# Turning the first layer's keys by DMA, and asking for the variances in mid-rotation

## The diff under test

The float16 keys are laid out so that each key head's chunk is one 128-column block, and one DMA transpose per batch turns all 16 blocks from SBUF to SBUF. The transposes of keys on TensorE, their places in PSUM and the copies by VectorE go, also those of the last batch. The loads of x, mask, output weights and Hadamard matrix are issued after the third batch's keys, and each later load stands behind the key transposes in the queue's order. In batches 1 to 3 the variances are formed after the second chunk's rotation, where all four chunks' sums of squares are waited for; in batch 0 they stay behind the fourth.

```diff
@@
         q4 = [view(NCH * HEADS * 64 // 2).bitcast(f16), hid.bitcast(f16)]
         k4 = [view(NCH * KV * 128 // 2).bitcast(f16), region_b[:, 0:NCH * KV * 128 // 2].bitcast(f16)]
         q4 = [t.rearrange("p (c h z d) -> p c h z d", c=NCH, h=HEADS, z=4) for t in q4]
-        k4 = [t.rearrange("p (c k z d) -> p c k z d", c=NCH, k=KV, z=8) for t in k4]
+        k4_flat = k4
+        k4 = [t.rearrange("p (k c z d) -> p k c z d", c=NCH, k=KV, z=8).rearrange("p k c z d -> p c k z d") for t in k4]
         W_ALL = KT * PAIRS * (QKS + VG)
...
@@
             load_xt0(0)
             for dst, src in ((ident[:, :], a["ident"]), (cos_t, a["cos"]), (sin_t, a["sin"])):
                 sp.dma_start(dst, src).then_inc(w0_loaded, 16)
+            def turn_keys(b):
+                sp.wait_ge(k_pairs_done, b + 1)
+                sp.dma_start(kt0[:, b].rearrange("p k (c t) -> p (k c) t", t=TOK), k4_flat[b % 2],
+                             transpose=True).then_inc((k_even_loaded, k_odd_loaded)[b % 2], 16)
+
             for b in range(1, BATCH):
                 if b >= 2:
                     sp.wait_ge(qkv_done, (b - 1) * NCH)
                 load_xt0(b)
-            for dst, src in ((x[:, :, :, :], a["x"]), (mask[:, :], a["mask"]),
-                             (w_out0, a["w_out0"]), (had[:, :, :], a["had"])):
-                sp.dma_start(dst, src).then_inc(consts_loaded, 16)
-
+                if b >= 2:
+                    turn_keys(b - 2)
             def load_part(i):
                 p, n = PART_ORDER[i], QKS + VG
@@
             sp.dma_start(w_raw, a["w_ff0"][0]).then_inc(ff0_loaded, 16)
             sp.dma_start(w_raw_too, a["w_ff0"][1]).then_inc(ff0_too_loaded, 16)
+            turn_keys(2)
+            for dst, src in ((x[:, :, :, :], a["x"]), (mask[:, :], a["mask"]),
+                             (w_out0, a["w_out0"]), (had[:, :, :], a["had"])):
+                sp.dma_start(dst, src).then_inc(consts_loaded, 16)
             load_part(0)
+            turn_keys(3)
             sp.wait_ge(w_raw_used, 2)
             sp.dma_start(w_raw, a["w_ff0"][2]).then_inc(ff0_loaded, 16)
             sp.wait_ge(w_raw_used, 4)
@@
             def act_high_parts(b):
                 act.wait_ge(rope_done, b + 1)
                 act.wait_ge(rstd_done, primed(b + 1))
-                act.wait_ge(k4t_placed, primed(max(b - 1, 0) * NCH))
+                if b:
+                    act.wait_ge(q4t_placed, (b - 1) * NCH)
+                if b >= 2:
+                    act.wait_ge((k_even_loaded, k_odd_loaded)[b % 2], 16)
                 q, k = q4[b % 2], k4[b % 2]
                 for c in range(NCH):
                     nc.scalar.activation(q[:, c, :, 0], rope_a[:, c, 0:C].rearrange("p (h d) -> p h d", d=HD), ACT.Copy,
@@
             act_high_parts(BATCH - 1)
             act_exp(0, 0)
             act_exp(0, 1)
+            act.wait_ge(k_even_loaded, 2 * 16)
             def act_w1_high(i):
                 if BATCHES_READ[i]:
@@
                     nc.vector.tensor_tensor(rb_h[:, c, :, hs:HD], qk[:, :, 0:hs],
                                             sin_t[:, c, hs:HD].unsqueeze(1).to_broadcast([128, turns, hs]),
                                             ALU.mult).then_inc(ropeparts_done, 1)
-                variance0(b)
+                    if c == (1 if b else NCH - 1):
+                        variance0(b)
                 dve.wait_ge(ropeparts_done, b * NCH + NCH)
                 nc.vector.tensor_tensor(rope_a, rope_a, rope_b, ALU.add).then_inc(rope_done, 1)
@@
                 dve.wait_ge(k_lo_done, 2 * b + 1)
                 nc.vector.tensor_copy(k[:, :, :, 3, :], k[:, :, :, 2, :]).then_inc(k_lo_done, 1)
                 dve.wait_ge(k_lo_done, 2 * b + 2)
-                kh = k.rearrange("p c k (y z) d -> p (c k) y (z d)", y=2)
+                kh = k4_flat[b % 2].rearrange("p (n y w) -> p n y w", y=2, w=64)
                 nc.vector.tensor_copy(kh[:, :, 1], kh[:, :, 0]).then_inc(k_pairs_done, 1)
-
-            def keep_keys(b):
-                for c in range(NCH):
-                    dve.wait_ge(k4t_placed, primed(b * NCH + (c + 1)))
-                    nc.vector.tensor_copy(kt0[:, b, :, c * TOK:(c + 1) * TOK],
-                                          ps[:, 4 + c, :].bitcast(f16)[:, 0:KV * TOK]
-                                          .rearrange("p (k t) -> p k t", k=KV)).then_inc(k4t_copied, 1)
             for b in range(BATCH):
                 rotate(b)
-                if b:
-                    keep_keys(b - 1)
                 scale_keys(b)
                 low_parts(b)
@@
                                                  ps[:, 6 + c % 2, :].bitcast(f16).rearrange("p (h t) -> p h t", h=8))
                 last.then_inc(last_q_copied, 1)
-            def keep_last_keys():
-                dve.wait_ge(last_k_turned, 1)
-                for c in range(NCH):
-                    last = nc.vector.tensor_copy(kt0[:, BATCH - 1, :, c * TOK:(c + 1) * TOK],
-                                                 ps[:, 6 + c // 2, :].bitcast(f16)[:, c % 2 * KV * TOK:(c % 2 + 1) * KV * TOK]
-                                                 .rearrange("p (k t) -> p k t", k=KV))
-                last.then_inc(last_k_copied, 1)
             def round_weights(n):
@@
                     dve.wait_ge(ff0_loaded, 16 * (n // 4) + 16)
                 if n:
                     dve.wait_ge(w_raw_used, n)
+                if n == 4:
+                    dve.wait_ge(k_odd_loaded, 2 * 16)
                 nc.vector.tensor_scalar(w_magic.bitcast(i32), raw[:, w].bitcast(i32), 0x7F800000, None,
                                         ALU.bitwise_and).then_inc(w_magic_ready, 1)
                 dve.wait_ge(w_magic_ready, 2 * n + 1)
@@
             take_enc(0)
             keep_last_queries(1)
             round_weights(1)
-            keep_last_keys()
             round_weights(2)
             normalise_enc(0)
             take_enc(1)
@@
                     last.then_inc(qkv_done, 1)
             def turn_qk(b):
-                pe.wait_ge(k4t_copied, primed(b * NCH))
+                if b:
+                    pe.wait_ge(q4t_copied, primed(b * NCH))
                 q4p = q4[b % 2].rearrange("p c (h a) z d -> p c h (a z d)", a=2)
-                k4p = k4[b % 2].rearrange("p c k z d -> p c k (z d)")
                 for c in range(NCH):
                     pe.wait_ge(q_pairs_done, b * NCH + (c + 1))
                     for h in range(8):
                         last = nc.tensor.transpose(ps[:, 4 + c, :].bitcast(f16)[:, h * TOK:(h + 1) * TOK],
                                                    q4p[:, c, h, :], ident16[:, :])
                     last.then_inc(q4t_placed, 1)
-                pe.wait_ge(k_pairs_done, b + 1)
-                for c in range(NCH):
-                    pe.wait_ge(q4t_copied, primed(b * NCH + (c + 1)))
-                    for k in range(KV):
-                        last = nc.tensor.transpose(ps[:, 4 + c, :].bitcast(f16)[:, k * TOK:(k + 1) * TOK],
-                                                   k4p[:, c, k, :], ident16[:, :])
-                    last.then_inc(k4t_placed, 1)
             def scores(u, s):
                 (b, k), (sc, j) = divmod(u, KV), divmod(s, 2)
@@
                 project_qkv(b + 1)
                 turn_qk(b)
             pe.wait_ge(q4t_copied, primed(NCH))
-            pe.wait_ge(k4t_copied, primed(NCH))
+            pe.wait_ge(k_even_loaded, 16)
             pe.wait_ge(ropeparts_done, BATCH * NCH)
             scores(0, 0)
             scores(0, 1)
@@
                                                    q4p[:, c, h, :], ident16[:, :])
                 last.then_inc(last_q_turned, 1)
-            def turn_last_keys():
-                pe.wait_ge(last_q_copied, 2)
-                pe.wait_ge(k_pairs_done, BATCH)
-                k4p = k4[(BATCH - 1) % 2].rearrange("p c k z d -> p c k (z d)")
-                for c in range(NCH):
-                    for k in range(KV):
-                        at_k = (c % 2 * KV + k) * TOK
-                        last = nc.tensor.transpose(ps[:, 6 + c // 2, :].bitcast(f16)[:, at_k:at_k + TOK],
-                                                   k4p[:, c, k, :], ident16[:, :])
-                last.then_inc(last_k_turned, 1)
-
-            pe.wait_ge(k4t_copied, primed((BATCH - 1) * NCH))
+            pe.wait_ge(q4t_copied, primed((BATCH - 1) * NCH))
             for u in range(UNITS):
                 b, k = divmod(u, KV)
                 for sc in range(NCH):
@@
                     if u == 0 and sc in (1, 3):
                         turn_last_queries(sc // 2)
-                    if (u, sc) == (1, 1):
-                        turn_last_keys()
                     if (k, sc) == (1, 2):
                         turn_enc(u - 1)
                     if b and (k, sc) == (1, 3):
@@
                     turn_enc(u)
                     if b == 0:
                         pe.wait_ge(consts_loaded, 4 * 16)
```

(14 more changed lines are left out.)

## What the kernel has to compute

```python
q = rms_norm(jnp.dot(x, q_kernel))        # 16 heads of 16
k = rms_norm(jnp.dot(x, k_kernel))        # 4 key heads of 16
v = jnp.dot(x, v_kernel)
...
q = (q * qcos + rotate_half(q) * qsin).astype(x.dtype)
k = (k * kcos + rotate_half(k) * ksin).astype(x.dtype)
...
logits = jnp.einsum('btkgh,bskh->bkgts', q * scale, k)
probs = jax.nn.softmax(logits.astype(jnp.float32), axis=-1).astype(logits.dtype)
encoded = jnp.einsum('bkgts,bskh->btkgh', probs, v)
return jnp.dot(encoded, out_kernel)
```

## Baseline

| what | value |
|---|---|
| median of 3 runs | 1138.2 us (1137.06 to 1142.48) |
| the profiled execution's own time, and its span | 1146.02 us, 1144.2 us |
| TensorE busy in the span | 94% |
| VectorE busy | 75% |
| ScalarE busy | 53% |
| GpSimd busy | 9% |

### One profiled run, no edit

The page is one execution under the profiler, slowest core; times in us unless marked ns, Lnnn a source line. Parts: engine busy times, 40 slices in busy tenths (PEclk is TensorE's granted clock), DMA queues, the critical chain, the costliest instruction groups (busy, mean ns, idle before and its releaser), DMA issues.

```text
span 1144.2 us, 23535 instructions
## 1 busy us (share of the span) xinstructions
PE 1075.7 (94%) x8667; PEld 683.1 (60%) x8680; DVE 858.8 (75%) x1768; ACT 608.6 (53%) x1865; POOL 104.7 (9%) x67
## 2 busy tenths in 40 slices
PE   6788888896899999999999999999999999899998
PEld 4423233243566767766666867676866767666665
DVE  5985576777888888688888478888578888576445
ACT  4886787775555554155555155555245555333332
POOL 2100000000230100101010000101000102200001
PEclk8899998998999999999999999999999999999999
DMA  5221102020100001000001000000002002001111
GB/s 202 86 69 42 33 10 84 10 65 1 74 2 1 0 0 20 1 2 1 0 0 19 2 1 1 0 0 18 2 1 80 1 0 55 1 1 19 37 37 38
DMA packets 24786, 29.04 MB, mean 25 GB/s; under 512 B 19472, under 2 KB 20496, under 8 KB 23824
## 3 DMA queue, kind: packets, MB, share of 16 engines
q1 hardware_dynamic: 24720, 28.13, 7.8%
HBM read 21.05 MB, written 2.10 MB: 20 GB/s over the span
## 4 chain that ended last, share of the span: by engine, by line
PE 72%; DVE 16%; issue 4%; ACT 4%; DMA 1%; POOL 1%; DVEq 0%; POOLq 0%; ACTq 0%
PE ps L1533 12%; PE ps L1518 10%; PE ps L1812 7%; PE ps L1936 6%; PE ps L1774 5%; PE ps L1944 3%; PE ps L1757 3%; DVE region_b_sb L1124 3%; PE ps L1685 2%; PE ps L1427 2%; PE ps L1732 2%; PE ps L1673 2%; PE ps L1768 2%; PE ps L1469 2%; ACT region_b_sb L620 2%
## 5 line engine op out<-in xcount | busy, mean ns | idle before, releaser
L1533 PE MATMUL ps<-region_a_sb 128*128 (+1 forms) x768 | 186.5, 379 | 0.6 <-ACT region_b_sb L578 0.6
L499 ACT ACTIVATE region_b_sb<-ps 128x1024 f32<-128x1024 f32 x128 | 123.2, 1025 | 35.9 <-PE ps L1417 35.8
L1518 PE MATMUL ps<-region_a_sb 128*128 128x512 f16 x564 | 127.5, 379 | 1.6 <-DVE region_b_sb L1058 1.2
L584 ACT ACTIVATE region_b_sb<-ps 128x256 f32<-128x256 f32 x128 | 51.9, 405 | 130.9 <-PE ps L1533 130.9
L1533 PEld LDWEIGHTS ps<-region_a_sb 128*128 128x128 f16 x768 | 72.3, 98 | 69.4 <-issue 5.3
L1080 DVE RECIPROCAL region_b_sb<-region_b_sb 128x512 f32<-128x512 f32 x32 | 107.3, 3353 | 1.1
L415 POOL TENSOR_TENSOR region_b_sb<-region_b_sb,half_sb 128x8 f32<-128x8 f32 x32 | 52.4, 1636 | 546.0 <-DVE region_b_sb L1085 546.0
L609 ACT ACTIVATE region_a_sb<-ps 128x128 f32<-128x128 f32 x256 | 66.9, 282 | 47.8 <-PE ps L1774 47.8
L1518 PEld LDWEIGHTS ps<-region_a_sb 128*128 (+1 forms) x564 | 55.1, 98 | 61.2 <-DVE region_b_sb L1058 1.7
L620 ACT ACTIVATE region_b_sb<-ps,region_b_sb 128x64 f32<-128x64 f32 x256 | 77.8, 334 | 18.1 <-DVE region_b_sb L1155 16.0
L1812 PE MATMUL ps<-w_out_sb,region_b_sb 128*128 128x256 f16 x768 | 85.6, 273 | 0.0
(11 more groups left out here) (197 smaller groups left out, 2054.1 us busy)
## 6 DMA issues: line engine op xcount, KB each, us to landing
w_out_sb<-in_w_all SPq DMA_DIRECT2D x16, 448.0 KB, 4.0
region_b_sb<-in_x_t SPq DMA_DIRECT2D x4, 512.0 KB, 3.7
x_sb<-in_x SPq DMA_DIRECT2D x1, 2048.0 KB, 8.0
region_b_sb<-in_w_ff SPq DMA_DIRECT2D x2, 1024.0 KB, 8.5
region_b_sb<-in_w_out SPq DMA_DIRECT2D x1, 2048.0 KB, 8.0
region_a_sb<-in_w_ug SPq DMA_DIRECT2D x1, 2048.0 KB, 7.8
out_x<-x_sb SPq DMA_DIRECT2D x3, 512.0 KB, 2.6
w_out_sb<-in_w_ff SPq DMA_DIRECT2D x1, 1024.0 KB, 11.9
```

Of the source, the lines that this page charges most:

```text
L499: nc.scalar.activation(probs[:, s % 4], ps[:, 2 * (s % 2):2 * (s % 2) + 2, :], ACT.Exp).then_inc(exp_done, 1)
L1518: last = nc.tensor.matmul(ps[:, bank, :], columns_of(w, k, p, n * 128, 128), xp[:, k, :], start=(i == 0), stop=(i == len(products) - 1))
L1533: last = nc.tensor.matmul(ps[:, c % 2, :], xp[:, k, c * TOK:(c + 1) * TOK], columns_of(w, k, p, QKS, VG), start=(i == 0), stop=(i == len(p ...
```

## On the chip

About level: a run takes 0.34% less time than it did.

The kernel after takes 1136.22 us (median of 13 runs, 1135.23 to 1138.66) against 1140.02 us for the kernel before in the same series (13 runs, 1137.06 to 1145.22). The ratio is 0.9966, with a 95% interval of 0.9953 to 0.9979: about 3.9 us faster, between 2.4 and 5.4. The profiled execution took 1136.22 us, with a span of 1134.0 us.

The account below looks back on a forecast made before the run. The prediction took VectorE to set the pace in the first layer's preparation, with ScalarE near behind. Gains of 3.6 us there and 1.3 us in the first attention batch summed to about 5 us: 1133.2 us, between 1130.0 and 1137.5.

Parts of the forecast that it names:

- the copies hid the power, so both must go: First layer's preparation, batches 1 to 3: dropping VectorE's 1.42 us copies alone wins little; with early power, about 1.6 us a batch.
- the 0.20 us wait for the power: Preparation, each of batches 1 to 3: after copying turned keys, VectorE still waits 0.20 us for GpSimd's power.
- The preparation's share: Batches 1 to 3 of the first layer's preparation: 1.2 us a batch instead of 1.6, 3.6 us for three.
- fear of ScalarE's queue: Preparation: ScalarE, copying turned queries until 48.74, has only 1.4 us of slack, so 1.2 us a batch is taken.
- The power's length: GpSimd's power in the preparation: about 2.7 us, overlapping the other two chunks and the add if requested after two.
- The attention's share: First attention batch: the last keys' VectorE copies, 1.41 us in an unbroken row, go, giving about 1.3 us more.
- The reading of the wait: First attention batch: the product at 75.64 waited 1.51 us for the normalisation behind VectorE's row, though ScalarE is named.
- The sum: Whole kernel: preparation 3.6 plus attention 1.3, about 5 us, as later work keeps its order; 1133.2 us.
- The slower way that was feared: Preparation: TensorE keeps 0.51 of its clock, two batches' projections take 5.4 us more each; about 1144; slower chance 0.08.

## Looking back

### Why the prediction was right in its mechanism, and which sizes were off

**The main cause.** In the preparation, VectorE copied turned keys for 1.42 us between the rotation's last add and the scaling of the keys, and in two of three batches it then still waited 0.20 us for GpSimd's power, which was asked for after the whole rotation; both are gone, and a batch on VectorE fell from 10.74 to 9.32 us. The three batches took 32.20 us before (22.03 to 54.23) and 27.94 after (22.16 to 50.10), 4.26 us less; with the first batch 0.13 us later, that is 4.13 us at the first exponential (52.36 to 48.23 us), and the measured gain is 3.9 us (ratio 0.9966, interval 0.9953 to 0.9979).

**That the copies hid the power, so both must go: right.** With only the keys turned by DMA, VectorE waited 1.53 us for the power in the place of the copies, the three batches still took 32.20 us, and the time did not change measurably (1141.38 us, ratio 1.0008, interval 0.9993 to 1.0023). With only the power asked for early, the copies still stood there for 1.41 us, the three batches took 31.20 us, and the time did not change measurably (1138.71 us, ratio 0.9992, interval 0.9979 to 1.0006). So on VectorE the two halves won nothing and 1.00 us alone, and 4.26 us together. In one detail the prediction's reading was wrong: it took the 0.20 us wait for the power, seen in one batch, for each of the three. In the middle batch VectorE waited 0.25 us for TensorE's key transposes instead, and the power was done.

**The preparation's share: under-sized.** The prediction took 1.2 us a batch for fear of ScalarE's queue, 3.6 us in all; the trace shows 1.42 us a batch and 4.13 us at the end of the stage. In the last batch, 3.02 us from the add's start to the scaling's (47.08 to 50.10) became 1.58 (44.49 to 46.07): of the 1.6 us that the prediction saw there, 1.44 came off. ScalarE did not become the limit: it still waited 0.65 us for VectorE's add before it wrote the high parts. In the trace before it had waited 0.51 us at a time for TensorE's projections; without the key transposes in between them it waited for none in the last two batches.

**The power's length: over-sized.** The prediction carried 2.7 us over to its new place. It took 1.64 us there, so it ended before the add began. (The 2.7 us were those of a stretch that ends at 50 us; the whole operation took 2.81 us before.) With 2.7 us it would have ended at about 45.5, still ahead of the add's end at 45.98, so the error did not touch the sum.

**The attention's share: over-sized.** The prediction gave 1.3 us for the last keys' copies leaving the first attention batch. The reading of the wait was right: the product that had waited 1.51 us, put down to ScalarE in the trace before, waited 1.08 us for the normalisation on VectorE in the trace after. The code waits for that normalisation there, and in both traces the product starts 0.15 to 0.16 us after its end (75.06 + 0.42 and 70.33 + 0.42). VectorE's lead went from 3.61 us ahead of those copies (68.46 to 64.85) to 4.75 us behind them (70.93 to 66.18), 1.14 us more, and with the last keys alone put back on TensorE and VectorE, the same product came 1.21 us later. But 0.52 us were first lost in that stretch: eight products took 1.59 us, in a stretch (50 to 55 us) granted 0.53 of the clock, where they had taken 1.06 us. The net was 4.74 - 4.13 = 0.61 us.

**The sum: near, and partly by luck.** The prediction added 3.6 and 1.3 to 4.9 us; the trace shows 4.13 and 0.61, together 4.74. The two errors, 0.53 too little and 0.69 too much, nearly cancel. The time it gave, 1133.2 us, counted from 1138.2 us, a median of three runs; in the series with the kernel after, the kernel before took 1140.02 us, and this makes up 1.8 of the 3.0 us between 1133.2 and the measured 1136.22.

**The slower way that was feared did not come as described.** The prediction priced a projection at half clock at 5.4 us more each, if TensorE, with fewer transposes, stayed at 0.51 of its clock through the preparation. The projections kept their speed (5.38 and 5.40 us), and the clock from 20 to 30 us was 0.83 instead of 0.51. That rise is not owed to the missing transposes: with only the power asked for early, and the key transposes still on TensorE, it was 0.83 too. What came instead was half clock between the preparation and the attention: 0.50 from 45 to 50 us, after TensorE had been busy for only 2.16 of the 5 us before. Whether it cost the 0.52 us at the eight products behind it is not shown: with only the power asked for early, the clock was 1.00 from 45 to 50 us, fell to 0.54 from 50 to 55, and the same eight products took 1.76 us.

**From the trace to the total.** The lead in the trace is 4.74 us at the product, the medians differ by 3.8. The profiled executions themselves differ by more (1146.02 and 1136.22 us), and the clock has a part in that: in the trace before, the first output projection took 5.41 us against 3.72 after, in a stretch granted 0.66 of the clock against 1.00, and a further stretch from 200 to 225 us had 0.91 against 1.00. Whether the change has to do with it stays open, with one trace of each kernel: that projection took 6.39 us with only the keys turned by DMA, and 3.72 us with only the power asked for early and with the last keys put back on TensorE. Among executions whose mean granted clock was 0.986, the spans average 1138.3 us before (8 executions), 1133.4 us after (4), and 1134.4 us with the last keys put back (3): 4.9 and 3.9 us ahead, close to the traces' leads at the product, counted from each trace's first power: 4.86 us (75.64 - 15.03 against 70.90 - 15.15) and 3.65 us (against 72.55 - 15.59). This is rough: at the same clock the one execution with only the keys turned by DMA stands at 1135.9 us, 2.4 us ahead, where its trace gives 0.76. The mean clock itself was lower after the change (0.984 over 13 executions against 0.986 over 24 before), which fits the missing microsecond; no run isolated that, so it stays a reading, as does whether the last keys' 1.2 us reach the end: with them put back the median was the same 1136.22 us.

### What to carry to other kernels

When an engine works right up to the moment an awaited result arrives, that work is nearly free, and removing it alone turns it into a wait, as it did here. Remove it and move the request earlier, together. Look for the instruction that gates the stage (here a request made after four chunks that could be made after two) and count what is left to cover it. When the gain is a few microseconds in a thousand, judge it by the stage's own rows and by many executions, since single executions of one kernel differ by more.

### What the runs showed of the hardware

GpSimd's power on the same 128x8 values took 2.81 to 2.83 us wherever VectorE was adding two SBUF tensors when it started (the kernel before, the kernel with only the keys turned by DMA, and the first batch of every kernel), and 1.64 to 1.65 us wherever VectorE worked from PSUM and one SBUF table meanwhile (the kernel after, that with the last keys put back on TensorE, and that with only the power asked for early). In the kernel before it started at 47.26 while the add ran from 47.08 to 48.57; the 1.3 us that were left of the add are about the difference of 1.2 us. The Trainium skill, page "SBUF — State Buffer", section "Who interferes with whom", says that a VectorE instruction with two SBUF inputs contends with a GpSimd instruction that reads SBUF, and that one with at most one SBUF input, outside the two-port modes, does not; these traces agree. The early request thus also made the power itself shorter, which the prediction did not see.

TensorE's clock was lower where it had lost work and was short of it: in the three kernels with the keys turned by DMA it was granted 0.50 from 45 to 50 us, half its clock, where the two that turn keys on TensorE had 1.00. In the 5 us before, TensorE was busy for 1.7 to 2.2 us in the three, and for all 5.00 us in the two. The stretch from 50 to 55 us had 0.53 after and 0.59 before, so the attention began at half clock in both. Read in stretches of 0.2 to 0.4 us, full clock was back at about 54.7 us in the kernel after, 6.4 us behind the first exponential, and at 57.8 us in the kernel before, 5.4 us behind it. With only the power asked for early it was 6.8 us; what sets this no run shows.
